# Text up projection split into 128 and 64 contraction rows, with ScalarE's order of a step changed

## The diff under test

- Up projection: `h1` gets 64 more columns, a copy of its features 128 to 191, and is turned into two tiles of 128 rows: features 0 to 127, and the last 64 features twice, in rows 0 to 63 and in rows 64 to 127. Each chunk takes one product over 128 rows and one over 64; even chunks use the lower 64 rows, odd chunks the upper ones. The 64-row products of all chunks stand at the end of a step. The bias moves from a row of ones to the gelu's bias operand.
- The gelus: six over 256 columns (before: three over 512), all after the copies of the probabilities. A dummy gelu that loads the table stands after the last exponential.
- The copies of the turned inputs (`hT`, `h1T`) go from VectorE to ScalarE, and VectorE goes on to masks 4 and 5 at once.
- ScalarE does exponential 4 ahead of the copies of the first queries and keys, and exponential 5 ahead of the copy of the last queries.
- TensorE's weighing waits for the gelus' third part too. The last pair, which runs within the joint part, has its own form (`up_alone`), in which an odd chunk waits for the even one.
- The weights of the up projection come in five transfers, one of them the bias.

```diff
+        w1 = sb("w1", [128, FF + FF // 2])
+        b1 = sb("b1", [128, FC])
-        h1T = sb("h1T", [KD + 1, KT, 2 * T])
+        h1T = sb("h1T", [128, 2, 2 * T])
...
+        def up_at(y, m):
+            if alone(y):
+                return TXT[(3, 1, 2)[m // 2]][:, m % 2 * 2 * T:m % 2 * 2 * T + 2 * T]
+            at = (0, 2) if m >= 4 else (3, 1)
+            lo = (0, 2 * T)[m in (2, 3, 5)]
+            return TXT[at[m % 2]][:, lo:lo + 2 * T]
+        def gelu_of(y, c):
+            return ((0, 1), (2, 3), (4, 5))[c] if alone(y) else ((0, 2), (1, 3), (4, 5))[c]
...
@@ ScalarE
             def gelu(y, c, first=False):
-                act.wait_ge(s_up[c], y + 1)
+                act.wait_ge(s_up[c // 2], y + 1 + (alone(y) and c == 1))
...
-                a.activation(f[:, 2 * c:2 * c + 2, :], up_at(y, c).rearrange("p (c t) -> p c t", c=2), ACT.Gelu).then_inc(s_gelu[c], 1)
+                for m in gelu_of(y, c):
+                    i = a.activation(f[:, m, :], up_at(y, m), ACT.Gelu, bias=b1[:, m:m + 1])
+                i.then_inc(s_gelu[c], 1)
...
                 prob(s, 3)
+                if not last:
+                    hT_copy(s + 1, False)
                 prob_T(s, 2, first)
                 prob_T(s, 3, first)
+                if not first:
+                    h1T_copy(s - 1, second)
...
+                prob(s, 4)
                 if not last:
                     first_queries_and_keys(s + 1, False)
-                prob(s, 4)
+                prob(s, 5)
+                if not first:
+                    a.activation(table[:, 1:2], ones_row[0:1, 0:1], ACT.Gelu)
                 if not last:
                     last_queries(s + 1, False)
-                prob(s, 5)
+                prob_T(s, 4, first)
+                prob_T(s, 5, first)
                 if not first:
                     gelu(s - 1, 0, second)
-                prob_T(s, 4, first)
-                if not first:
                     gelu(s - 1, 1)
-                prob_T(s, 5, first)
-                if not first:
                     gelu(s - 1, 2)
...
@@ VectorE
-                divided_and_shifted(0, y, ln1, lambda u: h1[:, u, :], s_h1)
+                for lo, hi, at in ((0, D, 0), (128, D, D)):
+                    for u in range(2):
+                        i = v.scalar_tensor_tensor(h1[:, u, at:at + hi - lo], n1[:, u, lo:hi], rs[0][:, u:u + 1], ln1[:, 1, lo:hi], ALU.mult, ALU.add)
+                i.then_inc(s_h1, 1)
...
-                if not last:
-                    hT_copy(s + 1, False)
-                if not first:
-                    h1T_copy(s - 1, second)
                 mask_and_max(s, 4, first)
                 mask_and_max(s, 5, first)
...
@@ TensorE
                     pe.wait_ge(s_gelu[0], y)
+                    pe.wait_ge(s_gelu[2], y)
...
+            def up_first_rows(y, c, keys=True):
...
+                    if keys:
+                        pe.wait_ge(s_q4, y + 3)
+                        pe.wait_ge(s_k4, y + 3)
+                for m in ((0, 1, 2, 3), (4, 5))[c]:
+                    t.matmul(up_at(y, m), w1[:, m * 128:(m + 1) * 128], h1T[:, 0, :], start=(m not in (2, 3)), stop=False)
...
+            def up_last_rows(y, c):
+                for m in ((0, 1, 2, 3), (4, 5))[c]:
+                    rows_ = slice(64 * (m % 2), 64 * (m % 2) + 64)
+                    lo = FF + m // 2 * 128
+                    i = t.matmul(up_at(y, m), w1[rows_, lo:lo + 128], h1T[rows_, 1, :], start=False, stop=(m >= 2))
                 i.then_inc(s_up[c], 1)
...
                 if y is not None:
-                    mlp_up(y, 0)
+                    up_first_rows(y, 0)
                 if not last:
                     project_qk4(s + 1)
                 transpose_probs(s, 4)
-                if y is not None:
-                    mlp_up(y, 1)
                 transpose_probs(s, 5)
                 if y is not None:
-                    mlp_up(y, 2)
+                    up_first_rows(y, 1, not last)
+                    up_last_rows(y, 0)
+                    up_last_rows(y, 1)
```

More of the change, by code:

```diff
@@ L80, in program @@
         eps = sb("eps", [128, 2, 3])
-        table = sb("table", [1, 1])
+        table = sb("table", [1, 2])
         tick = sb("tick", [128, 1])
@@ L86, in program @@
         wo = sb("wo", [KD + 1, KT, D])
-        w1 = sb("w1", [KD + 1, KT, FF])
+        w1 = sb("w1", [128, FF + FF // 2])
+        b1 = sb("b1", [128, FC])
         w2 = sb("w2", [128, FC, D])
@@ L150, in program @@
         n2 = sb("n2", [128, 2, D])
-        h1 = sb("h1", [128, 2, D])
+        h1 = sb("h1", [128, 2, 256])
         h1b = sb("h1b", [128, 2, D])
-        h1T = sb("h1T", [KD + 1, KT, 2 * T])
+        h1T = sb("h1T", [128, 2, 2 * T])
         f = sb("f", [128, FC, 2 * T])
@@ L206, in program, with alone @@
         IMG_AT = (0, 3)
-        def up_at(y, c):
-            return TXT[2] if c == 2 and isinstance(y, int) and y == STEPS - 1 else TXT[(3, 1, 0)[c]]
+        def alone(y):
+            return isinstance(y, int) and y == STEPS - 1
+        def up_at(y, m):
[6 more added lines that the diff above has]
+            return ((0, 1), (2, 3), (4, 5))[c] if alone(y) else ((0, 2), (1, 3), (4, 5))[c]
         def down_at(y):
@@ L277, in program @@
         s_h1, s_h1b, s_h1T_ps, s_h1T = sem("s_h1"), sem("s_h1_with_bias"), sem("s_h1T_psum"), sem("s_h1T")
-        s_up, s_gelu, s_down = sems("s_up_psum", 3), sems("s_gelu", 3), sem("s_down_psum")
+        s_up, s_gelu, s_down = sems("s_up_psum", 2), sems("s_gelu", 3), sem("s_down_psum")
+        s_even = sem("s_even_half_of_up")
         s_stored = sem("s_result_stored")
@@ L318, in _ @@
             sp.dma_start(low_rows[:], a_["low_rows"]).then_inc(s_ident, 16)
-            weights = (("wqk", s_qk_ps), ("wv", s_v_ps), ("wo", s_wo_ps), ("ln1", s_h1b), ("w1", s_up[2]), ("w2", s_z[1]), ("ln2", s_hid))
+            weights = (("wqk", s_qk_ps), ("wv", s_v_ps), ("wo", s_wo_ps), ("ln1", s_h1b), ("w1", s_gelu[2]), ("w2", s_z[1]), ("ln2", s_hid))
             before = {"ln2": PAIRS, "w2": 1}
             each = {"wqk": 2}
-            landings = {"wqk": 144, "wv": 32, "wo": 32, "ln1": 32, "w1": 32, "w2": 16, "ln2": 16}
+            landings = {"wqk": 144, "wv": 32, "wo": 32, "ln1": 32, "w1": 80, "w2": 16, "ln2": 16}
             def load(name, l):
@@ L327, in load @@
                     sp.dma_start(w2[:], a_["w2"][bass.ds(l, 1)].rearrange("o (c p) d -> p (o c) d", p=128)).then_inc(dma_w[name], 16)
+                elif name == "w1":
+                    for to, rows_, k in ((0, slice(0, KD), 0), (KD, slice(0, 32), 1)):
+                        sp.dma_start(w1[to:to + rows_.stop, 0:FF], a_["w1"][bass.ds(l, 1), rows_, k, :].rearrange("o p m -> (o p) m")).then_inc(dma_w[name], 16)
+                    units = a_["w1"][bass.ds(l, 1), 32:KD, 1, :].rearrange("o p (c e m) -> (o p) c e m", e=2, m=128)
+                    for e in range(2):
+                        sp.dma_start(w1[64 * e:64 * e + 64, FF:].rearrange("p (c m) -> p c m", m=128), units[:, :, e, :]).then_inc(dma_w[name], 16)
+                    bias = a_["w1"][bass.ds(l, 1), KD:KD + 1, 1, :]
+                    sp.dma_start(b1[:], bias.rearrange("o q (c p) -> (o q p) c", p=128), allow_slow_non_contiguous=True).then_inc(dma_w[name], 16)
                 elif name == "wqk":
@@ L338, in load @@
                 else:
-                    dst = {"wv": wv, "wo": wo, "w1": w1}[name]
-                    src = {"wv": a_["wqkv"][:, :, :, 2 * QKP:2 * QKP + D], "wo": a_["wo"], "w1": a_["w1"]}[name]
+                    dst = {"wv": wv, "wo": wo}[name]
+                    src = {"wv": a_["wqkv"][:, :, :, 2 * QKP:2 * QKP + D], "wo": a_["wo"]}[name]
                     for rows_ in (slice(0, KD), slice(KD, KD + 1)):
@@ L429, in with_bias @@
                 pool.wait_ge(s_z[1], y + 1)
-                g.tensor_tensor(h1b[:], h1[:], b2[:].unsqueeze(1).to_broadcast([128, 2, D]), ALU.add).then_inc(s_h1b, 1)
+                g.tensor_tensor(h1b[:], h1[:, :, 0:D], b2[:].unsqueeze(1).to_broadcast([128, 2, D]), ALU.add).then_inc(s_h1b, 1)
             def step(s, first=False, second=False, last=False):
@@ L508, in _, with hT_copy, h1T_copy @@
             a = nc.scalar
+            def hT_copy(s, first):
+                act.wait_ge(s_hT_ps, s + 1)
+                if not first:
+                    act.wait_ge(s_v_ps, s)
+                a.activation(hT[0:KD, :, :], TXT[2][0:KD, :].rearrange("p (k t) -> p k t", k=KT), ACT.Copy).then_inc(s_hT, 1)
+            def h1T_copy(y, first):
+                act.wait_ge(s_h1T_ps, y + 1)
+                if not first:
+                    act.wait_ge(s_up[1], y)
+                a.activation(h1T[:], TXT[1].rearrange("p (k t) -> p k t", k=2), ACT.Copy).then_inc(s_h1T, 1)
             def first_queries_and_keys(s, first):
@@ L581, in step @@
                     masks_of_steps(1, PAIRS)
+                prob(s, 4)
                 if not last:
                     first_queries_and_keys(s + 1, False)
-                prob(s, 4)
```

(75 more changed lines are left out.)

## The program it belongs to

```python
h = layer_norm(emb_word[input_ids] + emb_pos[:S][None], emb_ln_s, emb_ln_b)
for l in range(L):                                   # 4 layers
    q, k, v = (heads(h @ w[l] + b[l]) for w, b in ((Wq, bq), (Wk, bk), (Wv, bv)))
    a = band_attention(q, k, v, mask)                # softmax over tokens within +-64
    h = layer_norm(h + merged(a) @ Wo[l] + bo[l], ln1_s[l], ln1_b[l])
    f = jax.nn.gelu(h @ W1[l] + b1[l], approximate=False)     # 192 -> 768
    h = layer_norm(h + f @ W2[l] + b2[l], ln2_s[l], ln2_b[l]) # 768 -> 192
h = concatenate([image_embedding, h]); h = h + attn(layernorm(h)); h = h + ffn(layernorm(h))
```

## Where the time went without the edit

| | |
|---|---|
| time, median of 3 | 610.55 us (602.11 to 616.09) |
| profiled execution: time / span | 602.78 us / 600.9 us |
| TensorE busy | 568.3 us (95%) |
| VectorE busy | 378.8 us (63%) |
| ScalarE busy | 350.3 us (58%) |
| GpSimd busy | 176.1 us (29%) |
| TensorE clock granted, mean | 0.986 of full |
| DMA | 16.00 MB, mean 27 GB/s |

### One profiled run, no edit

How to read it: one execution, slowest core, us unless ns; L and a number is a source line. 1 busy time by engine, 2 the same in 40 slices (tenths; PEclk the granted TensorE clock), 3 DMA queues, 4 the chain that set the end, 5 groups by cost and what they waited for, 6 DMA issues and landing times. The chain is left out here.

```text
span 600.9 us, 16690 instructions
## 1 busy us (share of the span) xinstructions
PE 568.3 (95%) x6399; PEld 499.6 (83%) x6399; DVE 378.8 (63%) x926; ACT 350.3 (58%) x731; POOL 176.1 (29%) x237
## 2 busy tenths in 40 slices
PE   5889999999999999999999999888988999998997
PEld 5668888888898898898898898778877888887886
DVE  6846876786686776776677777745437436446431
ACT  1335755755756647647647557535785665674841
POOL 5722443443443344344334434501000000000000
PEclk9989999999999999999999999999997999998999
DMA  6960010001102002202002100000000000000000
GB/s 103 263 139 1 2 16 15 0 15 54 52 3 27 0 10 59 52 0 30 0 10 59 39 13 1 1 3 3 4 2 1 3 4 19 2 4 17 3 14 21
DMA packets 36054, 16.00 MB, mean 27 GB/s; under 512 B 24975, under 2 KB 35173, under 8 KB 36010
## 3 DMA queue, kind: packets, MB, share of 16 engines
q1 hardware_dynamic: 35626, 14.59, 10.8%
q0 software_dynamic: 384, 0.79, 0.7%
HBM read 14.37 MB, written 1.01 MB: 26 GB/s over the span
## 5 line engine op out<-in xcount | busy, mean ns | idle before, releaser
L423 POOL TENSOR_TENSOR ps<-ps,mx 128x512 f32<-128x512 f32 x96 | 100.0, 1042 | 173.8 <-DVE mx L869 173.8
L866 DVE TENSOR_TENSOR ps<-banks_s,mask 128x512 f32<-128x512 f32 x96 | 65.5, 682 | 43.2 <-PE banks_s L1322 43.2
L1394 PE MATMUL banks_m<-h1T,w 97*128 97x256 f32 (+1 forms) x384 | 91.4, 379 | 0.9 <-DVE h1T L944 0.8
L561 ACT ACTIVATE pT<-banks_s 128x512 f32<-128x512 f32 x96 | 54.0, 596 | 47.5 <-PE banks_s L1331 47.5
L1394 PEld LDWEIGHTS banks_m<-h1T,w 97*128 97x128 f32 (+1 forms) x384 | 70.0, 189 | 10.3 <-DVE h1T L944 1.0
L652 ACT ACTIVATE ps<-banks_s,jmx 82x164 f32<-82x164 f32 x192 | 58.1, 396 | 33.9 <-DVE jmx L1054 33.9
L555 ACT ACTIVATE ps<-ps 128x512 f32<-128x512 f32 x96 | 60.0, 627 | 21.5 <-POOL ps L423 21.5
L1404 PE MATMUL banks_m<-w,f 128*128 128x192 f32 x384 | 68.9, 330 | 0.0
L869 DVE TENSOR_REDUCE mx<-ps 128x4 f32<-128x512 f32 x96 | 65.9, 686 | 3.3
L1404 PEld LDWEIGHTS banks_m<-w,f 128*128 128x128 f32 x384 | 61.6, 190 | 4.7 <-issue 4.6
L1054 DVE TENSOR_REDUCE jmx<-banks_s 82x3 f32<-82x492 f32 x64 | 38.4, 659 | 33.0 <-PE banks_s L1520 33.0
(11 more groups left out here) (217 smaller groups left out, 1021.4 us busy)
## 6 DMA issues: line engine op xcount, KB each, us to landing
w<-in_w SPq DMA_DIRECT2D x8, 576.0 KB, 4.1
ln<-in_ln SPq DMA_DIRECT2D x8, 192.0 KB, 3.0
jw<-in_jw SPq DMA_DIRECT2D x2, 576.0 KB
hid<-in_patches SPq DMA_DIRECT2D x1, 864.0 KB
out<-jout SPq DMA_DIRECT2D x8, 96.0 KB
wqk<-in_wqkv SPq DMA_DIRECT2D x8, 72.0 KB
wv<-in_wqkv SPq DMA_DIRECT2D x4, 144.0 KB
hid<-in_conv_w SPq DMA_DIRECT2D x1, 576.0 KB
```

The costliest lines, as they stand in the source:

```text
L423: g.tensor_tensor(ps[i][:], ps[i][:], m, ALU.subtract).then_inc(s_centred, 1)
L561: a.activation(pT[i][:].rearrange("p r t -> p (r t)"), turned_bank(i), ACT.Copy).then_inc(s_pT, 1)
L866: v.tensor_tensor(ps[i][:].rearrange("p (u j) t -> p u j t", u=2), score_bank(i).rearrange("p (u j t) -> p u j t", u=2, j=2), m, ALU.add). ...
L1394: i = t.matmul(up_at(y, c)[:, q * 2 * T:(q + 1) * 2 * T], w1[0:kdim(k), k, m * 128:(m + 1) * 128], h1T[0:kdim(k), k, :], start=(k == 0), s ...
```

## Expected

TensorE, busy 278.94 of 280 us, was taken to pace the text steps; 23.14 - 1.4 + 0.8 + 0.3 - 0.1 gives about 22.7 us, some 7 us gained over 15 steps, about 1 us lost in the last: 604 us, range 592 to 614.

## Measured

Change in run time: +1.0%.

The changed kernel takes 611.64 us (median of 20 runs, 605.67 to 621.47), the kernel before 604.27 us beside it (20 runs, 602.07 to 624.38). The ratio is 1.0101, 95% interval 1.0066 to 1.0135: about 6 us slower. (Ratios here leave disturbed runs out, so they can differ a little from the ratio of two medians.)

What follows compares the result with a forecast made beforehand.

Steps and rivals of the forecast that it cites:

- the two new waits: On TensorE in each step: 0.8 us before weighing for the last gelu, 0.3 us before the fifth and sixth up products.
- Three pairs save 1.4 us: Up projection on TensorE: 64-row products run side by side, three pairs saving 3 x 0.475 = about 1.4 us a step.
- the old wait for the last copy of probabilities: A wait in the step of the kernel before, for the last probability copy; its removal was counted as 0.1 us saved.
- A new wait of 0.8 us: Weighing on TensorE waits for the last of six gelus (2.3 us), against the last pair (0.5) and scores (1.07).
- 0.3 us for the query copy behind the table load: The 1.28 us gelu table load precedes the query copy that the fifth and sixth up products need: estimated 0.3 us.
- The sum: Step length: 23.14 - 1.4 + 0.8 + 0.3 - 0.1 gives about 22.7 us, a gain of 0.45 us a step.
- The input copies and the sooner masks do not matter: Input copies leave VectorE, masks come about 1 us sooner; TensorE was not waiting, so this only makes room for the table load.
- The forecast loss of 1 us in the last step's serialised products: In the last step the products are serialised, which was to cost about 1 us back.
- The strongest way to slower: 64-row pairs do not overlap: first four take 1.9 us, gelus and weighing come 0.95 us later, time about 618 us.

## Looking back

### Why the prediction failed

The forecast was 604 us, reckoned from 610.55 us, a median of three runs: 0.45 us less in each of 15 steps, from 23.14 to about 22.7. Measured: 611.64 against 604.27 us, ratio 1.0101 (1.0066 to 1.0135), and a step of 23.65 us. The direction was wrong, though the two new waits that decided it had been named. That 611.64 lies within the range of 592 to 614, and the change within the 2% that had the chance 0.60, is owed to the width of both and not to the sum.

**Main cause: weighing waits for all six gelus, which now begin only behind the last up products.** In the changed kernel's step TensorE reaches weighing (the products of turned probabilities and values) and stands still until the last gelu is done; from the start of the scores to weighing it takes 2.34 us where it took 1.08. That is 1.26 us a step, more than the 1.21 us that the narrower products save. With only the order of the gelus changed, so that the banks which weighing overwrites are read after four gelus and not six, the step fell from 23.65 to 22.92 us, with the same work on every engine.

**"Three pairs save 1.4 us": right in kind, somewhat too large.** Twelve records on 64 rows (six products) took 1.57 us where eight (four products) on 96 rows took 1.90, so the pairs do run side by side. Together with 0.1 us for the old wait for the last copy of probabilities the forecast took 1.5 us off; by the distances between starts on TensorE the up projection became 1.21 us shorter. Part of the difference is the unit: 0.475 us is a quarter of the recorded length of four products, which holds the modelled end of the last one, while from start to start four take 1.74 us (198.98 to 200.72 in the kernel before), so that three save 1.31. Part stands at the seams, where the rows of the products change: from the last two 128-row products to the 64-row ones it took 1.03 us where two products of one form take 0.87 (199.46 to 200.33, two query and key products), and the 0.33 us in which no weights are loaded there are marked by the profile as issue, not as a wait for another engine. The Trainium skill's page "TensorEngine Tiling (Array Packing)", under "Key Properties", says: "Mode switching requires drain". These rows agree; the drain itself was not measured alone.

**"A new wait of 0.8 us" for the gelus: the step that failed.** The forecast set 2.3 us of gelus against the last pair of products (0.5) and the scores (1.07). The six gelus took 2.29 us, as estimated. But they began 0.32 us ahead of the scores, not 0.5 (203.87 against 204.19 in the changed kernel), and weighing began 0.37 us after the last gelu's end (203.87 + 2.29 = 206.16, weighing at 206.53), for which the sum had nothing. So -0.32 + 2.29 + 0.37 = 2.34 us from scores to weighing, less the old 1.08: 1.26 and not 0.8.

**"0.3 us for the query copy behind the table load": too small.** The wait of the fifth and sixth up products was 0.46 us (1.33 in place of 0.87 from the turns of the probabilities to them). With the load of the gelu table moved behind that copy 0.29 of it went and the step fell by 0.28 us to 23.37. The other 0.17 us stayed; these products also wait, as they did not before, for VectorE's copy of the last keys, but no run shows that it is this copy.

**The sum.** Forecast -1.5 + 0.8 + 0.3 = -0.4; measured -1.21 + 1.26 + 0.46 = +0.51 us a step. Each of the three terms was off to the favourable side, by 0.3, 0.46 and 0.16 us, and a net of 0.4 us out of terms that size had no margin. Over twelve steps the two profiles differ by 6.2 us, about the 6 us of the ratio; their whole spans differ by only 3.0 us, as the profile of the kernel before came 3.4 us later to these steps, with a lower clock granted ahead of them (0.85 against 1.00 from 40 to 60 us).

**"The input copies and the sooner masks do not matter": held.** The stretch from weighing to the next query and key products is 13.12 us in both kernels. The forecast loss of 1 us in the last step's serialised products did not show as a net: from the last weighing to the end both profiles take 210 us.

**The strongest way to slower was the wrong one.** It was that the half products would not overlap. They do: in an order that breaks most pairs up the twelve records took 2.10 us and the step 24.19. ScalarE's amount of work as such is no cause either: cutting the gelus to 1.57 us (three of 512 columns, the bias left out) gave a step of 22.94 us, and merely reordering them, with no work cut, gave 22.92.

### What to carry over

When work is gathered at the end of a pipelined step, ask which of the next step's writes need its buffers, and lay the chain end to end: last producer, all consumers, hand-over, next writer. Here a saving of 1.21 us on the busiest engine was used up by a wait of 1.26 us, and ordering the consumers by who needs their banks gave 0.73 us of it back without any work less. When the net of a forecast is about a third of its largest term, its sign is hardly forecast. The prediction gave a loss of over 2% the chance 0.13, and gave the small loss that came no chance of its own.

### What the runs showed of the hardware

- A hand-over (from the end of the last gelu that is waited for to the start of weighing) cost 0.36 to 0.39 us in the steady steps of the changed kernel and of all its variants (with wide gelus, by the rows of a group: 199.45 + 1.57 to 201.39). In the changed kernel's last step, where weighing comes right behind 64-row products instead of the scores and waits for no query and key copies, it was 0.15 us (391.43 + 2.29 to 393.87). The scores of the kernel before began at 183.05, 0.05 us after the copy that they waited for (182.38 + 0.62). Which part of the longer one is the change of the products' shape and which the further waits that stand before weighing was not taken apart.
- Narrow gelus with a per-partition bias cost more than their share: 2.29 us for six of 256 columns against 1.57 us for three of 512 without it. The Trainium skill's page "ScalarE: Activation LUTs", under "What ACT_TABLE_LOAD costs", puts each pointer operand at about 93 ns. The rows agree in direction, but they mix the bias with the split in two.
- Products on the two row halves overlap even out of neighbouring pairs: in the order 0, 2, 4 on the lower rows, then 1, 3, 5 on the upper ones, the twelve records took 2.10 us, about 0.5 us more than in pairs, not the 0.95 of two further products of 0.475 us. Only the first two and the last two records run alone; then two records start within 0.01 us of each other, at 0.54 us, where records of the changed kernel that share their rows start 0.21 us apart or more. So, read from this spacing, a product on the upper rows already runs there, ahead of the third product on the lower rows, which stands before it in the program.
